# An embedding tower on one core: layer 1 in 19.5 steps with the copies of h made inside SBUF, layer 0 in six and a half, sums for four units at once

## The diff under test

- Layer 0 has six full steps (2 split) and one of 512 columns. In the latter the two 64-row halves of a tile hold the two column halves of the same pairs, and TensorE multiplies each half alone into its bank.
- Layer 1 has one step with two fields by 64 h, one of 512 columns (one field by 64 h, laid out in halves in the same way) and 18 with four fields by 32 h. Ten tiles of x are loaded for each unit instead of five.
- The h rows are not stored in DRAM. ScalarE writes them to `h_pair`, and eleven transfers inside SBUF make the other copies (`h_pair`'s second half, `h_half`, two tiles `h_quad`).
- The direct half of layer 0 is kept so that two pairs of units lie above each other on the partitions, and its sums run once for four units. The dense inputs and the top weights follow that layout.
- The tiles of x for layer 0 have one buffer instead of two, there are three split buffers instead of two, and layer 0 of the next unit is placed after steps 0, 2, 4, 6, 8, 10 and 12.

```diff
 SH = 3
 ROWS0 = SH * F
-PRODUCTS0 = ((0, 0), (1, 0), (0, 1), (1, 1), (0, 2), (1, 2), (0, 3))
-STEPS0 = len(PRODUCTS0)
-TURNED = 20
-RING = SH * TURNED + ROWS0
-Q, V = 8, 5
-G, U = 16, 4
-STEPS1 = U * V
+PRODUCTS0 = ((0, 0), (1, 0), (0, 1), (1, 1), (0, 2), (1, 2))
+STEPS0 = len(PRODUCTS0) + 1
+TURNED = (0, 17)
+EXTRA = (63, 72)
+HALF_A = ((11, 49), (29, 15))
+HALF_B = ((29, 10), (1, 39), (8, 15))
+HROWS = P // 2
+WRAP = 6
+RING = SH * 59 + 1
+FQ = 9
+STEPS1 = 2 + 2 * FQ
+LAYS = 1 + FQ
 STEPS = STEPS0 + STEPS1
-SPLIT0 = (0, 3, 6)
-SPLIT1 = (1, 3, 6, 10, 11, 16, 17)
+SPLIT0 = (1, 4)
+SPLIT1 = (3, 4, 8, 9, 10, 13, 14)
 WHOLE0 = tuple(s for s in range(STEPS0) if s not in SPLIT0)
 WHOLE1 = tuple(s for s in range(STEPS1) if s not in SPLIT1)
-AFTER = (0, 1, 2, 3, 4, 5, 6)
+ORDER0 = SPLIT0 + WHOLE0
+AFTER = (0, 2, 4, 6, 8, 10, 12)
 NZ = 4
-NS = 2
-NR = 4
-NX = 4
-NH = 8
+NS = 3
+NX = 6
...
 def turn_before(u):
 
-    return 14 if u == 0 else 2
+    return 13 if u == 0 else 3
 
 
...
+        bases = sb("bases", [P, 2 * C])
+        x_ring = sb("x_ring", [P, C])
+        x_more = sb("x_more", [P, 2 * C])
+        half_a = sb("half_a", [P, BANK])
+        half_b = sb("half_b", [P, BANK])
+        x_lay = sb("x_lay", [P, NX * C])
+        x_last = sb("x_last", [P, BANK])
+        h_quad = [[sb(f"h_quad{n}_{k}", [P, C]) for k in range(2)] for n in range(2)]
+        h_pair = sb("h_pair", [P, C])
...
-            def load_bases(u):
-                sp.wait_ge(x_stored[u % 2], 32 * (u // 2) + 32)
+            def load_base(u, c):
+                if u >= 1:
+                    sp.wait_ge(z_made, at0(u - 1, 4 + c) + 1)
+                first = SH * TURNED[c]
+                src = x_rows[u, first:first + ROWS0:SH, :].unsqueeze(1).to_broadcast([F, SH, C])
+                sp.dma_start(base[c][0:ROWS0, :], src).then_inc(base_loaded[c], 16)
+                sp.dma_start(base[c][ROWS0:P, :], x_rows[u, EXTRA[c]:EXTRA[c] + P - ROWS0, :]).then_inc(base_loaded[c], 16)
+
+            def load_more(u, t):
+                if u >= 1:
+                    sp.wait_ge(z_made, at0(u - 1, 2 * t + 1) + 1)
+                sp.dma_start(more[t], x_rows[u, 3 * SH * t:3 * SH * t + P, :]).then_inc(more_loaded[t - 1], 16)
+
+            def load_halves(u):
+                if u >= 1:
+                    sp.wait_ge(z_made, at0(u - 1, STEPS0 - 1) + 1)
+                for dst, loaded, runs in ((half_a, half_a_loaded, HALF_A), (half_b, half_b_loaded, HALF_B)):
+                    p = 0
+                    for f, rows in runs:
+                        src = x_rows[u, SH * f:SH * (f + rows - 1) + 1:SH, :]
+                        for n in range(2):
+                            sp.dma_start(dst[n * HROWS + p:n * HROWS + p + rows, :],
+                                         src[:, n * BANK:(n + 1) * BANK]).then_inc(loaded, 16)
+                        p += rows
+
+            def load_lay(u, m):
+                n = LAYS * u + m
+                if n >= NX:
+                    pu, pm = divmod(n - NX, LAYS)
+                    sp.wait_ge(z_made, at1(pu, 2 * pm + 1 if pm else 0) + 1)
+                if m == 0:
+                    first = SH * 4 * FQ
+                    src = x_rows[u, first:first + SH + 1:SH, :].unsqueeze(1).to_broadcast([2, H, C])
+                else:
+                    first = SH * 4 * (m - 1)
+                    src = x_rows[u, first:first + 3 * SH + 1:SH, :].unsqueeze(1).to_broadcast([4, QUAD, C])
+                sp.dma_start(lay(u, m), src).then_inc(lay_loaded[n % NX], 16)
+
+            def load_last(u):
+                if u >= 1:
+                    sp.wait_ge(z_made, at1(u - 1, 1) + 1)
+                src = x_rows[u, SH * (F - 1), :].rearrange("(n c) -> n c", n=2).unsqueeze(1).to_broadcast([2, H, BANK])
+                sp.dma_start(x_last[:, :], src).then_inc(last_loaded, 16)
+
+            def copy_h(u):
+                sp.wait_ge(h_pair_made, u + 1)
+                sp.dma_start(h_pair[H:P, :], h_pair[0:H, :]).then_inc(h_pair_copied, 16)
+                for n in range(2):
+                    sp.dma_start(h_half[n * H:(n + 1) * H, :], h_pair[0:H, n * BANK:(n + 1) * BANK]).then_inc(h_half_copied, 16)
                 if u >= 2:
...
+                    sp.wait_ge(z_made, at1(u - 2, STEPS1 - 1) + 1)
+                for k in range(2):
+                    for n in range(4):
+                        sp.dma_start(h_quad[u % 2][k][n * QUAD:(n + 1) * QUAD, :],
+                                     h_pair[k * QUAD:(k + 1) * QUAD, :]).then_inc(h_quad_copied[k], 16)
 
             def body(u):
-                load_lay(u, 3)
-                load_lay(u, 4)
-                if 0 < u < UNITS - 2:
-                    load_bases(u + 2)
+                more_follow = 0 < u < UNITS - 2
+                load_lay(u, 6)
+                if u + 1 < UNITS:
+                    load_last(u + 1)
+                load_lay(u, 7)
+                load_lay(u, 8)
+                load_lay(u, 9)
+                if u + 1 < UNITS:
+                    load_lay(u + 1, 0)
+                if more_follow:
+                    sp.wait_ge(x_stored, 32 * (u + 2) + 32)
+                    load_base(u + 2, 0)
                     load_more(u + 2, 1)
                 if u + 1 < UNITS:
-                    load_lay(u + 1, 0)
-                if 0 < u < UNITS - 2:
+                    load_lay(u + 1, 1)
+                if more_follow:
+                    load_base(u + 2, 1)
                     load_more(u + 2, 2)
                 if u + 1 < UNITS:
-                    load_lay(u + 1, 1)
-                if 0 < u < UNITS - 2:
-                    load_more(u + 2, 3)
+                    load_lay(u + 1, 2)
+                if more_follow:
+                    load_halves(u + 2)
                 if u + 1 < UNITS:
-                    for k in range(U):
-                        load_hlay(u + 1, k)
-                    load_lay(u + 1, 2)
+                    load_lay(u + 1, 3)
+                    load_lay(u + 1, 4)
+                    copy_h(u + 1)
+                    load_lay(u + 1, 5)
                 if u == 0:
-                    load_bases(2)
-                    for t in range(1, 4):
-                        load_more(2, t)
+                    sp.wait_ge(x_stored, 32 * 2 + 32)
+                    load_base(2, 0)
+                    load_base(2, 1)
+                    load_more(2, 1)
+                    load_more(2, 2)
+                    load_halves(2)
 
...
+            def half_product(ps, place, w, last):
+
+                pe.wait_ge(z_made, place + 1)
+                for n in range(2):
+                    rows = slice(n * HROWS, (n + 1) * HROWS)
+                    mm = nc.tensor.matmul(ps[:, n * BANK:(n + 1) * BANK], w[rows, :],
+                                          z[WHOLE_NO[place] % NZ][rows, 0:BANK], start=False, stop=last)
                 mm.then_inc(z_used, 1)
 
...
-                if s in SPLIT0:
+                if s == STEPS0 - 1:
+                    half_product(half(psA, u), at0(u, s), w0[:, ORDER0.index(s), :], True)
+                elif s in SPLIT0:
                     n = SPLIT0.index(s)
-                    split_product(half(psA, u), at0(u, s), ROWS0, w0_hi[:, n, :], w0_lo[:, n, :], s == 0, s == STEPS0 - 1)
+                    split_product(half(psA, u), at0(u, s), P, w0_hi[:, n, :], w0_lo[:, n, :], s == 0, False)
                 else:
-                    product(half(psA, u), at0(u, s), ROWS0, w0[:, s, :], s == 0, s == STEPS0 - 1)
+                    product(half(psA, u), at0(u, s), P, w0[:, ORDER0.index(s), :], s == 0, False)
 
             def step1(u, s):
                 if s == 0 and u >= 2:
                     pe.wait_ge(relu1_done, u - 1)
-                if s in SPLIT1:
+                if s == 1:
+                    half_product(half(psB, u), at1(u, s), w1[:, WHOLE1.index(s), :], False)
+                elif s in SPLIT1:
                     n = SPLIT1.index(s)
                     split_product(half(psB, u), at1(u, s), P, w1_hi[:, n, :], w1_lo[:, n, :], s == 0, s == STEPS1 - 1)
                 else:
...
             def keep_x(u):
 
                 act.wait_ge(x_turned, u + 1)
-                if u >= 2:
-                    act.wait_ge(x_stored[u % 2], 32 * (u // 2))
-                    act.wait_ge(z_made, at0(u - 2, 1) + 1)
-                nc.scalar.activation(half(x_ring, u)[0:ROWS0, :], half(psA, u)[0:ROWS0, :], ACT.Copy).then_inc(x_kept, 1)
+                if u >= 1:
+                    act.wait_ge(x_stored, 32 * u)
+                    act.wait_ge(z_made, at0(u - 1, 1) + 1)
+                nc.scalar.activation(x_ring[:, :], half(psA, u), ACT.Copy).then_inc(x_kept, 1)
                 act.wait_ge(x_kept, u + 1)
-                act.dma_start(x_rows[u, 0:ROWS0, :], half(x_ring, u)[0:ROWS0, :]).then_inc(x_stored[u % 2], 16)
-                act.dma_start(x_rows[u, ROWS0:RING, :], half(x_ring, u)[0:RING - ROWS0, :]).then_inc(x_stored[u % 2], 16)
```

(245 more changed lines are left out.)

46 lines of the change are left out of this document (15 added, 31 removed).

## The computation

```python
e = stack([tbl_f[ids[:, f]] for f in range(39)], axis=1)        # (2048, 39, 16)
z0 = einsum('bid,bjd->bdij', e, e).reshape(B, 16, 39 * 39)
cur0 = relu(einsum('bdk,kl->bld', z0, W0))                      # W0: (1521, 128)
next_h, direct0 = split(cur0, 2, axis=1)                        # 64 rows each
z1 = einsum('bid,bjd->bdij', e, next_h).reshape(B, 16, 39 * 64)
cur1 = relu(einsum('bdk,kl->bld', z1, W1))                      # W1: (2496, 128)
z = sum(concatenate([direct0, cur1], axis=1), axis=-1)          # sum over the 16 numbers
h = concatenate([z, dense_ctx], axis=1)                         # (2048, 208)
h = maximum(h @ W_top1 + b_top1, 0)
h = maximum(h @ W_top2 + b_top2, 0)
y = h @ W_top3
```

## The kernel as it stood

| | |
|---|---|
| time, median of 3 | 1619.69 us |
| profiled execution, its own time | 1619.46 us |
| span of the profile | 1617.6 us |
| TensorE matmul (PE) busy | 1501.7 us, 93% |
| VectorE (DVE) busy | 1447.8 us, 90% |
| ScalarE (ACT) busy | 482.6 us, 30% |
| bytes moved by transfers | 273.75 MB |
| chain of work that ended last | PE 59%, DVE 26%, issue 10% |

### Profiler output for the unedited kernel

How to read it: one execution, slowest core, us unless ns; L and a number is a source line. 1 busy time by engine, 2 the same in 40 slices (tenths; PEclk the granted TensorE clock), 3 DMA queues, 4 the chain that set the end, 5 groups by cost and what they waited for, 6 DMA issues and landing times.

```text
span 1617.6 us, 13509 instructions
## 1 busy us (share of the span) xinstructions
PE 1501.7 (93%) x4496; PEld 825.0 (51%) x4496; DVE 1447.8 (90%) x1315; ACT 482.6 (30%) x495; POOL 975.5 (60%) x628
## 2 busy tenths in 40 slices
PE   0278999999999999999999999999999999999999
PEld 0144555555555555555555555555555555555533
DVE  0267999999999999999999999999999999999920
ACT  0122323333333323232333233232333232322222
POOL 6788888888585858678585858678585830000000
PEclk9789999999999999999999999999999999999999
DMA  3567766777667766667767776667667676664500
GB/s 81 137 160 196 199 184 175 191 183 191 180 189 178 207 182 176 187 176 194 190 177 188 197 193 175 182 185 195 185 174 193 186 202 171 178 185 110 137 1 0
DMA packets 93980, 273.75 MB, mean 169 GB/s; under 512 B 18635, under 2 KB 28747, under 8 KB 93717
## 3 DMA queue, kind: packets, MB, share of 16 engines
q1 hardware_dynamic: 64822, 236.15, 54.8%
q10 hardware_dynamic: 9120, 31.59, 5.6%
q0 software_dynamic: 19968, 5.15, 3.0%
HBM read 241.22 MB, written 31.60 MB: 169 GB/s over the span
## 4 chain that ended last, share of the span: by engine, by line
PE 59%; DVE 26%; issue 10%; POOL 2%; DMA 2%; ACT 0%; DVEq 0%; SPq 0%; ACTq 0%
PE psB L297 29%; DVE z L510 9%; PE psA L297 8%; DVE z_split L510 8%; PE psB L313 5%; DVE z_lo L518 4%; DVE r L554 4%; PE psB L306 4%; PE psB L309 4%; POOL emb L277 2%; PE psB L377 2%; PE psA L289 2%; PE psA L313 1%; PE psA L306 1%; PE psA L309 1%
## 5 line engine op out<-in xcount | busy, mean ns | idle before, releaser
L277 POOL DMA_INDIRECT emb<-in_tbl,ids_all x624 | 975.3, 1563 | 336.1 <-issue 186.5
L297 PE MATMUL psB<-z,w 128*128 128x512 f32 x1664 | 747.9, 593 | 10.0 <-DVE z L510 9.9
L437 ACT ACTIVATE z_hi<-z_split 128x1024 fp32r<-128x1024 f32 (+1 forms) x320 | 338.5, 1058 | 1016.3 <-DVE z_split L510 1004.2
L510 DVE TENSOR_TENSOR z<-h_lay,x_lay 128x1024 f32<-128x1024 f32 x416 | 499.0, 1218 | 12.2 <-DMA h_lay<-h_rows 11.7
L297 PEld LDWEIGHTS psB<-z,w 128*128 128x128 f32 x1664 | 313.1, 190 | 344.3 <-issue 302.0
L518 DVE TENSOR_TENSOR z_lo<-z_split,z_hi 128x1024 fp32r<-128x1024 f32 (+1 forms) x320 | 392.0, 1225 | 1.1 <-ACT z_hi L437 1.1
L510 DVE TENSOR_TENSOR z_split<-h_lay,x_lay 128x1024 f32<-128x1024 f32 x224 | 266.8, 1214 | 0.8 <-DMA h_lay<-h_rows 0.7
L297 PE MATMUL psA<-z,w 117*128 117x512 f32 x512 | 242.0, 595 | 0.0
L306 PE MATMUL psB<-z_hi,w_hi 128*128 128x512 f32 x448 | 183.1, 490 | 0.7 <-ACT z_hi L437 0.5
L313 PE MATMUL psB<-z_lo,w_hi 128*128 128x512 f32 x448 | 145.5, 406 | 21.4 <-DVE z_lo L518 19.5
L297 PEld LDWEIGHTS psA<-z,w 117*128 117x128 f32 x512 | 97.6, 191 | 110.9 <-issue 101.6
(11 more groups left out here) (39 smaller groups left out, 590.7 us busy)
## 6 DMA issues: line engine op xcount, KB each, us to landing
x_lay<-x_rows SPq DMA_DIRECT2D x160, 512.0 KB, 7.0
h_lay<-h_rows SPq DMA_DIRECT2D x128, 512.0 KB, 7.4
x_more<-x_rows SPq DMA_DIRECT2D x96, 512.0 KB, 7.1
x_rows<-x_ring ACTq DMA_DIRECT2D x32, 468.0 KB
base_a<-x_rows SPq DMA_DIRECT2D x32, 468.0 KB
base_b<-x_rows SPq DMA_DIRECT2D x32, 468.0 KB
emb<-in_tbl,ids_all POOLq DMA_INDIRECT x624
h_rows<-r ACTq DMA_DIRECT2D x32, 256.0 KB, 4.6
```

Source lines behind the costliest of these rows:

```text
L277: nc.gpsimd.indirect_dma_start(emb[t % 2][:, f * D:(f + 1) * D], None, tables[f], bass.IndirectOffsetOnAxis(ids_all[:, t, f:f + 1], 0)).th ...
L297: mm = nc.tensor.matmul(ps[:, cs], w, z[WHOLE_NO[place] % NZ][0:k, cs], start=first, stop=last)
L437: nc.scalar.activation(z_hi[n % NS][0:k, :], z_split[n % NS][0:k, :], ACT.Copy).then_inc(z_hi_made, 1)
L510: nc.vector.tensor_tensor(out[0:k, :], a[0:k, :], b[0:k, :], ALU.mult).then_inc(z_made, 1)
```

## A guess before measuring

VectorE was taken to set the pace: 42.5 us a unit plus a 2 us stall makes 44.5, against about 45.3 before; 32 x 0.7 us is about 22 us less, so 1597 us, range 1555 to 1640.

## On the chip

Run time went up by 78.0%.

| | before | after |
|---|---|---|
| time, median | 1619.65 us | 2878.24 us (2866.79 to 2908.85, 10 runs) |
| ratio | | 1.7803 (95% interval 1.7742 to 1.7865) |
| span of the profile | 1617.6 us | 2875.8 us |
| VectorE busy | 1447.8 us | 1353.7 us |
| bytes moved | 273.75 MB | 344.28 MB |

The kernel became 78% slower, though VectorE has 94 us less to do. Lines of the page after: busy shares, the main transfer queue (packets, MB, share of 16 engines), two groups of VectorE (busy, mean ns, idle before them and what ended it), and two kinds of issues (KB each, median us to landing).

The account below looks back on a forecast made before the run.

Parts of the forecast that it names:

- The transfers grow from about 8.2 to 10.4 MB a unit: Transfers of each unit: 10.4 MB instead of about 8.2, taking 41 us at 254 GB/s, under the 44.5 us period.
- The copies queue behind 1 MB of loads and stall VectorE 4 us in every unit: Strongest slower case, h copies: period near 46.3 us, kernel about 1645 us; slower by over 0.2% was given 0.31.
- A stall of about 2 us a unit: VectorE, steps 0 to 3 of the next unit: waits about 2 us a unit for h copies issued after step 17.
- the 42.5 forecast: VectorE's time a unit after the change without the stall: 42.5 us, against about 45.3 us a unit before.
- its periods, 45.3 and 44.5 us: Time of one of the 32 units: about 45.3 us before the change, 44.5 us predicted after it with the stall.
- the 90 forecast: VectorE's work: 2.8 us a unit less from products, a split subtraction and layer 0 sums, some 90 us in all.
- overlap in part: TensorE's two steps of two 64-row products: partial overlap expected, a bound of about 44 us a unit; 45.0 serial, 43.5 overlapped.

## Looking back

### Why the prediction was wrong

The prediction was 1597 us (1555 to 1640), some 22 us less than before, and the kernel takes 2878.24 us, 1259 us more.

1. **The step that failed: "The transfers grow from about 8.2 to 10.4 MB a unit, which at 254 GB/s, the rate at a share of 0.95, takes 41 us."** By this the transfers would have hidden behind VectorE and TensorE. The rate came from loads that spread over 13 or 16 engines each; with one closing packet for each of these, 32 x 1988 and 1,206 for weights, indices and output are the 64,822 packets of the page before. The change describes nine of its ten tiles of x as 4 fields by 32 copies, and two loads, the tenth tile and the last field's, as 2 by 64. Such a transfer runs on 4 or 2 of the 16 engines. The trace shows it twice: counted in the same way with 4 and 2 engines for these loads, the packets of the queue add up exactly (98,768), and the engines' share falls from 0.70 before to 0.42 in the steady stretch, 0.22 in places. At the 124 GB/s of that stretch 10.4 MB take 84 us, an estimate, and a unit took 84.8 us (31 units between the first and the last product with `h_pair`, 135.0 to 2763.1 us).

2. **The main cause of the outcome is these narrow loads.** With the dimensions in the other order (32 groups of four fields, the 2 by 64 loads in two halves), same bytes and same order of issue, the kernel took 1719.85 us: 1158 of the 1259 us were the shape of these transfers. With only the two 2 by 64 loads spread it took 2575.07 us. In the kernel before, the same narrowing of its nine repeated tiles to 4 engines took it from 1620.3 to 2054.62 us. The Trainium skill, page "DMA: Bandwidth & Descriptors", section "Why a DMA increments its semaphore by 16 and not by 1", has the rule: a transfer uses the largest number up to 16 that divides the slowest dimension (of more than one entry) of both its sides. The packet counts of this case agree with it: 98,768 in the changed kernel, and 62,518 forecast and found for the narrowed kernel before. The same section of the Trainium skill adds that such transfers take the lowest-numbered engines. Small ones would then pile up on the same few; no run here shows engine numbers.

3. **"The copies queue behind 1 MB of loads and stall VectorE 4 us in every unit."** This way to the slower side named a chain that the trace has, with a tenth of its size and without its cause: the stall was 41 us a unit. Loads ahead of the copy held the queue, one of them for 10.45 us. The profile puts the whole wait on the h copy, but with the copies issued from ScalarE's queue instead the kernel still took 2823.89 us, and the waits, 1208 us, stood on the tiles of x.

4. **"A stall of about 2 us a unit" was too small even without that.** With the transfers spread VectorE waited 177.3 us for the copies in 31 places, 5.7 us each. That eats the gain: 1355.3 us of work are 42.4 us a unit, the 42.5 forecast, and with 5.7 and 0.9 us (waits for TensorE's products of layer 0, 27.3 us in all) that makes some 49 us. From the first product with `h_pair` to the last a unit took 48.4 us, against 45.3 before. So the kernel would have been about 100 us slower than before anyway, where a gain of 22 us was forecast. The eleven copies are costly on both queues tried: from ScalarE's queue the kernel took 1694.37 us, and with layer 0 moved ahead as well 1709.95 us, when ScalarE spent 8 us a unit on issuing and VectorE waited 134.1 us for its high parts. How far the kernel would fall with neither wait stays open. Two sums of the prediction are also loose: its periods, 45.3 and 44.5 us, differ by 0.8 us, which is 26 us in 32 units and not 22, and 42.5 us with a stall of 4 us is 46.5 us, some 1658 us and not 1645. Neither bears on the outcome.

5. **What held.** VectorE's work fell from 1447.8 to 1353.7 us, 94 us against the 90 forecast. The two products of 64 rows seem to overlap in part: in the changed kernel the next step's matmuls start 1.05 us after the first of the four matmul instructions of such a half step, where a whole step took 1.77 us before.

### What to carry to other kernels

Do not carry a bandwidth from one kernel's transfers to another's unless they spread over as many engines: look at the slowest dimension of every new transfer, and put the 16 or more repetitions outside and the few fields inside. A low share of the transfer engines beside a wait for a transfer is the sign to look for, and the packet count gives the proof. The transfer that the wait names may only stand behind the one that is slow; moving it to another queue tells the two apart.

### What the runs showed of the hardware

- An issue can hold its queue. In the changed kernel one load of `bases` held SyncE's queue 6.67 us in the median and up to 11.57 us; with the x loads spread the same load held it 0.86 us, at most 1.42. That it waits for loads ahead of it to drain fits this, but no run looks inside the queue.
- A short issue is not free either: with the h copies issued by ScalarE eight of them, 128 KB each, took 5.69 us of its time, 0.71 us each.
- While VectorE waited for the copy, TensorE was idle for 40 us and its granted clock went to 0.50, its level of 1.2 GHz, and the first four matmul instructions after the wait took 3.75 us instead of 1.88. This is small beside the wait: TensorE's busy time in all was 1538.7 us, and 1514.1 us with the loads spread.
